# Attention sums over four key tiles in one burst of TensorE, with the values read in place

## What was changed

`sum_unit` now takes four key tiles, one for each column group, and is issued once where two `sum_unit`s stood before; the order around it becomes two `exp_unit`s, each followed by a piece of maxima, one more piece, the sums, one piece. The values are read from `vst[:, u, h, :]`, and VectorE's copy of each head's values into `vh` is gone. ScalarE copies the sums out after the second exponential of the next head instead of the first.

```diff
--- before.py
+++ after.py
@@ -1462,13 +1462,13 @@
     CHUNKS = SEQ // CHUNK
     UNITS = FRAME_TILES * CHUNKS
     E_UNITS = TILES // 2
+    SUM_UNITS = TILES // GROUPS
     LOADS = 3
     with ExitStack() as ctx:
         def sb(name, shape, dt=F32):
             return ctx.enter_context(nc.sbuf_tensor(name, shape, dt))
 
         band = [sb(f"band{i}", [P, PARTS, BAND], BF16) for i in range(BUFFERS)]
-        vh = [sb(f"vh{i}", [P, TILES, ACC]) for i in range(2)]
         probs = [sb(f"probs{i}", [P, 2, FRAME]) for i in range(4)]
         maxima = sb("maxima", [P, 2, FRAME_TILES, CHUNKS])
         mx = sb("head_max", [P, FRAME_TILES])
@@ -1485,7 +1485,7 @@
         shift_in, filled = sem("shift_in"), sem("filled1")
         S = {name: sem(name) for name in (
             "max_scores", "max_reduced", "head_reduced", "max_turned", "shift_copied",
-            "v_copied_h", "exp_scores", "exp_done", "summed", "staged", "rows_out")}
+            "exp_scores", "exp_done", "summed", "staged", "rows_out")}
         FILLS = 3
         SHIFT_DMAS = 2
 
@@ -1604,18 +1604,15 @@
                                        start=False, stop=(part == PARTS - 1))
                 mm.then_inc(S["exp_scores"], 1)
 
-            def sum_unit(h, e):
-                par = h % 2
-                if e == 0:
-                    after(pe, S["v_copied_h"], h)
-
+            def sum_unit(h, s):
+
+                if s == 0:
                     after(pe, S["staged"], h - 1)
-                after(pe, S["exp_done"], E_UNITS * h + e)
-                for i in range(2):
-                    u = 2 * e + i
-                    g = u % GROUPS
-                    mm = pe.matmul(acc_ps[32 * g:32 * g + ACC, 0:FRAME], vh[par][:, u, :], probs[e % 4][:, i, :],
-                                   start=(u < GROUPS), stop=(u >= TILES - GROUPS))
+                after(pe, S["exp_done"], E_UNITS * h + 2 * s + 1)
+                for g in range(GROUPS):
+                    u = GROUPS * s + g
+                    mm = pe.matmul(acc_ps[32 * g:32 * g + ACC, 0:FRAME], vst[:, u, h, :],
+                                   probs[u // 2 % 4][:, u % 2, :], start=(s == 0), stop=(s == SUM_UNITS - 1))
                 mm.then_inc(S["summed"], 1)
 
             def maxima_at(j):
@@ -1634,22 +1631,26 @@
                 maxima_at(j)
             pe.wait_ge(shift_in, 16 * SHIFT_DMAS)
             exp_unit(0, 0)
+            exp_unit(0, 1)
             for h in range(HEADS):
-                for e in range(E_UNITS):
-                    slot = SLOTS * h + 2 * e
-                    if e < E_UNITS - 1:
-                        exp_unit(h, e + 1)
-                    elif h + 1 < HEADS:
-                        pe.wait_ge(shift_in, 16 * SHIFT_DMAS * (h + 2))
-                        exp_unit(h + 1, 0)
-                    slot_maxima(slot)
-                    sum_unit(h, e)
-                    slot_maxima(slot + 1)
+                for s in range(SUM_UNITS):
+                    slot = SLOTS * h + 4 * s
+                    for e in range(2 * s + 2, 2 * s + 4):
+                        if e < E_UNITS:
+                            exp_unit(h, e)
+                        elif h + 1 < HEADS:
+                            if e == E_UNITS:
+                                pe.wait_ge(shift_in, 16 * SHIFT_DMAS * (h + 2))
+                            exp_unit(h + 1, e - E_UNITS)
+                        slot_maxima(slot + e % 2)
+                    slot_maxima(slot + 2)
+                    sum_unit(h, s)
+                    slot_maxima(slot + 3)
 
         @block.scalar
         def _(act):
             def keep_sums(h):
-                after(act, S["summed"], last_of(h))
+                after(act, S["summed"], SUM_UNITS * h + SUM_UNITS - 1)
                 if h:
                     act.wait_ge(S["rows_out"], 16 * GROUPS * h)
                 act.activation(stage[:, :], acc_ps[:, 0:FRAME], ACT.Copy).then_inc(S["staged"], 1)
@@ -1658,10 +1659,10 @@
             for h in range(HEADS):
                 for e in range(E_UNITS):
                     after(act, S["exp_scores"], E_UNITS * h + e)
-                    after(act, S["summed"], E_UNITS * h + e - 4)
+                    after(act, S["summed"], SUM_UNITS * h + e // 2 - 2)
                     act.activation(probs[e % 4][:, :, :], exp_ps[e % 2][:, :, 0:FRAME], ACT.Exp)\
                        .then_inc(S["exp_done"], 1)
-                    if e == 0 and h:
+                    if e == 1 and h:
                         keep_sums(h - 1)
             keep_sums(HEADS - 1)
 
@@ -1688,17 +1689,10 @@
                 dve.tensor_scalar(mrow[:, :], turned_max(h), -1.0, None, ALU.mult)\
                    .then_inc(S["shift_copied"], 1)
 
-            def head_values(h):
-
-                after(dve, S["summed"], last_of(h - 2))
-                dve.tensor_copy(vh[h % 2][:, :, :], vst[:, :, h, :]).then_inc(S["v_copied_h"], 1)
-
             dve.memset(stage[:, :], 0.0).then_inc(filled, 1)
             dve.memset(acc_ps[:, :], 0.0).then_inc(filled, 1)
             dve.memset(maxima[:, :, :, :], 0.0).then_inc(filled, 1)
             dve.wait_ge(filled, FILLS)
-            head_values(0)
-            head_values(1)
             for j in range(MAX_UNITS + TURN_LAG):
                 h, unit = divmod(j, UNITS)
                 if j < MAX_UNITS:
@@ -1707,8 +1701,6 @@
                     head_max(h)
                 if h and unit == TURN_LAG - 1:
                     copy_shift(h - 1)
-                if h >= 2 and unit == UNITS // 2 + 2 and h < HEADS:
-                    head_values(h)
 
         @block.gpsimd
         def _(pool):
```

## The program it belongs to

```python
B, S, D_MODEL, H = (2, 256, 128, 16)        # the input itself is (1, 2048, 128)
HEAD_DIM = D_MODEL // H
...
scores = jnp.einsum('bhqd,bhkd->bhqk', q, k) * SCALING + position_bias
attn = jax.nn.softmax(scores, axis=-1)
ctx = jnp.einsum('bhqk,bhkd->bhqd', attn, v)
```

## Baseline

| what | value |
|---|---|
| median of 3 runs | 782.8 us |
| profiled execution, its own time | 780.91 us |
| its span, slowest core (core 1) | 779.1 us |
| spans of the eight cores | 771.2 to 779.1 us |
| attention loop (first to last matmul of `sum_unit`) | 67.2 to 338.2 us |
| TensorE busy, whole span | 693.1 us, 89% |
| VectorE, ScalarE busy, whole span | 591.8 us, 440.6 us |
| `reduce` (L1675) | 256 x 686 ns |
| `head_values` copy (L1694), from 100 to 400 us | 13 x 1753 ns |
| exponential (L1662) | 128 x 918 ns |

### Profiler output for the unedited kernel

The page is one execution under the profiler, slowest core; times in us unless marked ns, Lnnn a source line. Parts: engine busy times, 40 slices in busy tenths (PEclk is TensorE's granted clock), DMA queues, the critical chain, the costliest instruction groups (busy, mean ns, idle before and its releaser), DMA issues. The chain is left out here.

```text
span 779.1 us, 15871 instructions; the slowest of 8 cores (771.2 to 779.1 us)
## 1 busy us (share of the span) xinstructions
PE 693.1 (89%) x5723; PEld 375.2 (48%) x5723; DVE 591.8 (76%) x1212; ACT 440.6 (57%) x770; POOL 459.9 (59%) x350
## 2 busy tenths in 40 slices
PE   3559999999999999936899879999999999999985
PEld 2313332333333333203566655666676666666664
DVE  4877774778777776219898868888888888888873
ACT  3602443444444444523567756677777777777762
POOL 7570241355533340016888859887888898798760
PEclk9857998999999999986999999999999999999998
DMA  3441251112111110052552146336335336343220
GB/s 98 113 102 34 72 149 39 38 49 53 47 39 38 38 38 4 7 125 66 189 136 76 35 140 160 86 82 190 96 86 177 80 90 193 82 110 81 71 69 11
DMA packets 50175, 66.01 MB, mean 85 GB/s; under 512 B 11762, under 2 KB 31542, under 8 KB 49318
## 3 DMA queue, kind: packets, MB, share of 16 engines
q1 hardware_dynamic: 50098, 64.99, 30.6%
HBM read 50.92 MB, written 14.04 MB: 83 GB/s over the span
## 5 line engine op out<-in xcount | busy, mean ns | idle before, releaser
L1675 DVE TENSOR_REDUCE maxima<-max_ps 128x1 f32<-128x512 f32 (+1 forms) x256 | 170.9, 686 | 69.6 <-PE max_ps L1576 44.3
L1662 ACT ACTIVATE probs<-exp_ps 128x896 f32<-128x896 f32 x128 | 117.5, 918 | 173.1 <-PE exp_ps L1602 95.0
L1718 POOL TENSOR_SCALAR kst<-kmask,dcs 12x2048 bf16<-12x2048 bf16 x15 | 81.5, 5432 | 154.7 <-PE exp_ps L1599 147.7
L996 POOL TENSOR_TENSOR rn<-ss,minus_half 128x8 f32<-128x8 f32 x78 | 130.2, 1679 | 23.8 <-DVE ss L797 21.4
L1003 POOL TENSOR_TENSOR t<-t 128x512 f32<-128x512 f32 x78 | 99.3, 1274 | 39.7 <-DVE t L824 39.2
L1576 PE MATMUL max_ps<-kst,qst 84*128 84x512 bf16 (+1 forms) x256 | 104.2, 412 | 17.7 <-DMA band<-lines 17.5
L1617 PE MATMUL acc_ps<-probs,vh 128*9 128x448 f32 x512 | 119.3, 544 | 0.2 <-ACT probs L1662 0.2
L1576 PEld LDWEIGHTS max_ps<-kst,qst 84*128 84x128 bf16 (+1 forms) x256 | 25.6, 101 | 127.5 <-DVE maxima L1675 74.7
L447 PE MATMUL proj_ps<-wqkv,xs 128*128 128x512 f32 x156 | 82.4, 612 | 2.7 <-DVE t L824 1.8
L1599 PE MATMUL exp_ps<-qst,kst 85*128 85x448 bf16 x256 | 78.3, 360 | 2.4 <-DMA qst<-mrow 2.4
L822 DVE TENSOR_TENSOR t<-proj_ps,rot 128x512 f32<-128x512 f32 x78 | 53.6, 687 | 17.5 <-ACT sq L667 17.0
(11 more groups left out here) (192 smaller groups left out, 1310.2 us busy)
## 6 DMA issues: line engine op xcount, KB each, us to landing
vw<-v_rows SPq DMA_DIRECT2D x38, 512.0 KB, 6.2
v_rows<-vals SPq DMA_DIRECT2D x40, 256.0 KB, 2.0
wqkv<-in_L_ffn_Wqkv SPq DMA_DIRECT2D x6, 1536.0 KB, 9.9
kst<-k_rows SPq DMA_DIRECT2D x16, 288.0 KB
band<-lines SPq DMA_DIRECT2D x16, 288.0 KB
wo_l<-in_L_ffn_Wo SPq DMA_DIRECT2D x6, 512.0 KB, 11.3
w<-in_L_ffn_W SPq DMA_DIRECT2D x6, 341.0 KB
k_rows<-parts SPq DMA_DIRECT2D x3, 512.0 KB, 3.9
```

Source lines behind the costliest of these rows:

```text
L996: pool.tensor_tensor(rn[:, c, :], ss[:, c, :], minus_half[:, 0:HC], ALU.pow)\
L1662: act.activation(probs[e % 4][:, :, :], exp_ps[e % 2][:, :, 0:FRAME], ACT.Exp)\
L1675: dve.tensor_reduce(maxima[first:P, h % 2, qt, c:c + 1], max_ps[j % 3][first:P, :], AX.X, ALU.max)\
L1718: pool.tensor_scalar(kst[h % BUFFERS][0:FAR, :], kmask[:, :], dcs[:, h:h + 1], None, ALU.mult)\
```

## A guess before measuring

The prediction took TensorE to bound the attention loop: 60 us saved on the sums, less 7 us together for the weights' wait, late shifts and ScalarE's limit, gives 53 us, so about 730 us, range 718 to 750.

## Measured

Run time went down by 5.1%.

The changed kernel took 744.5 us (median of 10 runs) against 782.5 us of the kernel before on the same chip; the ratio of the comparable runs is 0.9485, 95% interval 0.9451 to 0.9518, so about 40 us less. In some executions two or more cores are granted a lower clock for part of the time, whatever the kernel, and take some per cent longer, so the ratios compare executions without that where there are enough.

The account below looks back on a forecast made before the run.

Parts of the forecast that it names:

- TensorE bounds the attention loop: Attention loop: from 200 to 250 us TensorE is busy all 50 us, VectorE 38.8 and ScalarE 23.2 us.
- Four groups would overlap as the later scores do: Sums in attention: four tiles issued together overlap almost four at once, about 117 ns per instruction; they took 233 ns.
- That is worth 60 us: Sums in attention: 512 instructions at 0.117 us each save 60 us; the timeline gave 55 us plus changeovers.
- changeovers: TensorE between bursts of sums: some 0.1 us saved for each of the 64 bursts that go away.
- The copies of the values are not on the path: VectorE in attention: dropping these copies gives it room for the faster pace and nothing more, as it is not the bound.
- The head that waits behind the weights loses the 3.8 us by which it got shorter: One attention head, waiting 2.42 us for its shift: transfers keep their length, so its 3.8 us becomes a longer wait.
- the time from the issue of the shift to its use: Every attention head: the shift's DMA has some 5 us instead of 7 and may be late by tenths.
- ScalarE limits the last heads, 1 us: Last head and a half of attention, without maxima: ScalarE's 0.92 us per exponential becomes the limit, some 1 us.
- The rival in which two groups run at once as before: Sums in attention: only changeovers are saved, about 774 us; the chance given to a result within 2% was 0.05.

## Afterwards

### Why the prediction came out right, and which terms were mis-sized

The forecast was 730 us with a range of 718 to 750; the kernel took 744.5 us (782.5 before, ratio 0.9485). The main cause of the gain is the one it named: four key tiles' float32 matmuls run on the four column groups at the same time. With the new order kept and the tiles put on two groups, a burst (the sums of four key tiles, issued together) took 1.61 us instead of 0.88 us, a head 16.75 us instead of 13.79 us, and the kernel 790.9 us, no faster than before the change. Two smaller terms of the forecast were off: the one head that waits behind the weights lost more than it had for it, and the end of attention was left out.

1. *TensorE bounds the attention loop.* Right. It was busy all 50 us of a stretch of 50 us, and the head shortened from 17.20 to 13.79 us with it; afterwards it is still busy 13.68 of those 13.79 us.

2. *Four groups would overlap as the later scores do, about 117 ns per instruction instead of 233.* Right: 60.2 us for 512 instructions, 118 ns each. The measure carried over from another matmul of the same kernel with the same width of group and the same data type. The Trainium skill, TensorEngine Tiling (Array Packing), under Key Properties, states that different tiles of the array can load weights and multiply in parallel, and under Theoretical Speedup up to 4x where a small dimension is 32 or less (here the 9 columns of the weights). This trace agrees, with two tiles in 0.86 us and four in 0.88 us.

3. *That is worth 60 us.* Mis-sized: 54. Busy time counts the last part of a burst's modelled duration, which the next matmul already overlaps: a burst of four is shown as 0.94 us and the next instruction starts after 0.88, one of two as 0.93 and 0.86. By starts, a head saves 8 x 0.86 - 4 x 0.88 = 3.4 us, and that is what it saved, 3.40 us, or 54 us in 16 heads. The forecast had this number too (64 bursts of 0.86 us, 55 us) and then added changeovers that were inside it already. How much joining two bursts saves was measured with two groups kept: 0.11 us per pair, 0.44 us per head, already part of the 3.40.

4. *The copies of the values are not on the path.* Right at the old pace: removing them alone gave 0.9998 (0.9966 to 1.003). At the new pace, where VectorE is busy 11.15 of 13.79 us without them, no run tells.

5. *The head that waits behind the weights loses the 3.8 us by which it got shorter, since the transfers keep their length.* The mechanism was right, and the term was too small. In each head a DMA of under 1 KB brings the next head's negated maxima (the shift); in the third head it is issued right behind 2 MB of weights. The transfers did keep their length: counted from the issue of the last weights, the mean core could start the scores that need the shift after 12.1 us before and 12.2 us after. But it reached these scores after 11.3 us before and 6.5 us after, 4.8 us earlier and not 3.8, because the new order also asks for the next head's first scores earlier: with the order changed and two groups kept, where a head is only 0.45 us shorter than before, it was 8.8 us already. So about half of the lost slack is the order's. The forecast had put the time from the issue of the shift to its use, in every head, at 5 us instead of 7; it is 3.56 us instead of 6.65. It also left out what follows a stall: on the slowest core 8.4 us without work were followed by almost 6 us at half clock, which cost 2.9 us more. Over the pace, that head cost the slowest core 5.4 us before and 11.4 us after, and the mean core 1.3 and 8.3 us. With the 2 MB of weights issued in five parts the kernel took 730.25 us, 0.9342 of before: this one term is worth some 11 us to the slowest core, and about 8 us to the mean one.

6. *ScalarE limits the last heads, 1 us.* About right in size. In the last two heads of the slowest core TensorE stood idle for 1.0 us, 0.6 of it waiting for ScalarE's probabilities in the last one; before the change it was 0.2 us.

7. *Not in the forecast: the end of attention.* From the last sums to the first matmul of the projection the time rose from 11.8 to 16.0 us, because 1.7 MB of earlier sums were issued some 3 us before the last store instead of 8 us. With most of them read back a head earlier the store was through in 2.9 us instead of 8.2, but the rest took longer, and only 0.8 of the 3.8 us that the mean core had lost came back.

So the forecast of 60 - 7 = 53 us should have read: 54 us of pace, minus 6 us at the weights, minus 4 us at the end, and about 2 us at the start and elsewhere, 42 us in the profiled execution. The rival in which two groups run at once as before was priced too low, at about 774 us: joined bursts do save 7 us of pace, but in the run with two groups the head behind the weights cost 7.7 us over the pace instead of 1.3, and the end of attention 1.6 us more, which took them back.

Still open: what spreading the weights gains in the old order was not measured, as every run of it had cores at a lower clock. Its four cores at full clock show heads of 17.20 us throughout and spans of 770.4 to 775.9 us.

### What to carry to other kernels

In these traces narrow float32 matmuls for different column groups overlapped when they stood next to each other in TensorE's order, and two bursts of two groups with other matmuls between them cost twice 0.86 us; count how many stand together, and take the price from a burst's start to the start of what follows, not from the busy sum. When a bound stage gets faster or its order changes, list the transfers that do not get faster and how long before its use each is issued: here a shift of under 1 KB behind 2 MB of weights and a last store behind 1.7 MB took back 10 of 54 us, and the weights alone returned 11 us to the slowest core when they were cut into parts of about 0.4 MB. Moving the small transfer ahead of the large one did not help, as the next small one then met the backlog.

### What the runs showed of the hardware that was not expected

- With 2 MB of weights outstanding, issuing itself was slow: with the shift moved ahead of the weights, SyncE needed 8.45 us behind them to issue a store of four DMAs that took 1.4 us elsewhere, and 4.9 us for one that took 0.70 us.
- The granted clock was 0.50 for the whole window from 112 to 118 us, which begins within the 8.4 us that TensorE stood still (to 115.0 us), and 0.77 in the next 6 us: the head took 11.4 us more than the pace in all.
- The same weights cost the cores unequally: 4.9 to 11.9 us beyond the pace after the change, in one execution.
- Values read from `vst`, where the tiles of a head lie 144 elements apart and not 9 as in the copy, load as fast: 89 ns median in both traces. Each load reads nine adjacent elements per partition either way.
